# Two attention + feed-forward layers: batch 1's residual rows loaded straight into the feed-forward layer's token places

## What was changed

Batch 1's residual tiles are issued first of the prefetch, ahead of batch 0's tiles and the weights, all 8 into places of their own: the feed-forward layer's places 8 to 15. The sums stay there; the store to x1 (x3) and the reload for batch 1 are gone. The statistics of all 16 tiles, the scales of batch 0 and the first two normalizations move into the output stage. TensorE waits for the last add before the feed-forward layer. The places in SBUF are laid out anew.

```diff
-        F1 = ffn_layer(1, x1, x2, ((0, 9472, 10496, 14592, 30720),
...
+        F1 = ffn_layer(1, x1, x2, ((39936, 25088, 26624, 28672, 26112, 30720),
+                                   [DM * k for k in range(15)] + [24064]))
...
-        def ffn_prefetch(sp, F):
+        def rest_loaded(eng, F, t):
+
+            if t < 4:
+                eng.wait_ge(dma["xo"][t], (48, 96)[F["n"] - 1])
+            else:
+                eng.wait_ge(dma["fw"][t - 4], 16 * F["n"])
+
+        def ffn_prefetch(sp, F, rest):
 
             s = F["s"]
+            for t in range(NT):
+                sp.dma_start(F["x"][NT + t], rest[SEQ + t * P:SEQ + t * P + P, :]).then_inc(dma["xo"][t] if t < 4 else dma["fw"][t - 4], 16)
+            for t in range(NT):
+                sp.dma_start(F["x"][t], F["src"][t * P:t * P + P, :]).then_inc(s["x"][t // 4], 16)
             for c in range(4):
                 sp.dma_start(F["W"][:, 2 * c:2 * c + 2, :].rearrange("p k n -> p (k n)"),
                              I["f_w"][:, 2 * c * NCOL:2 * (c + 1) * NCOL]).then_inc(s["w"], 16)
-            ffn_x_in(sp, F, 0, NT)
...
         def ffn_sync(sp, F):
             s = F["s"]
-            ffn_x_in(sp, F, NT, NTOK)
...
+        def ffn_beside_output(dve, F, ch, t):
+
+            step, inv_sqrt, scales, norm = ffn_steps(dve, F, ch)
+            ffn_stats(dve, F, ch, NT + t)
+            if 2 <= t <= 5:
+                ffn_stats(dve, F, ch, 2 * t - 4)
+                ffn_stats(dve, F, ch, 2 * t - 3)
+            if t == 6:
+                scales(0)
+                norm(0)
+                norm(1)
...
             dve.wait_ge(s["misc"], 48)
-            scales(0)
-            norm(0)
-            norm(1)
+            scales(1)
             for t in range(NTOK):
                 if t + 2 < NTOK:
                     norm(t + 2)
-                if 1 <= t <= 4:
-                    ffn_stats(dve, F, ch, NT + 2 * t - 2)
-                    ffn_stats(dve, F, ch, NT + 2 * t - 1)
...
-                if t == 5:
-                    scales(1)
...
                 if b + 1 == BATCH:
-                    ffn_prefetch(sp, F1)
+                    ffn_prefetch(sp, F1, x_in)
+                    break
...
+            pe.wait_ge(a["o_free"], 16 * BATCH)
...
-                    dve.wait_ge(a["xo"][t % 4], 16 * (2 * b + t // 4 + 1))
+                    if b + 1 < BATCH:
+                        dve.wait_ge(a["xo"][t % 4], 16 * (t // 4 + 1))
+                    else:
+                        rest_loaded(dve, F1, t)
...
-                        x = a_EX[:, t % 4, c * 512:c * 512 + 512]
+                        rows = a_EX[:, t % 4, :] if b + 1 < BATCH else F1["x"][NT + t]
+                        x = rows[:, c * 512:c * 512 + 512]
                         dve.tensor_tensor(x, x, bank[:, n % 2, :], ALU.add).then_inc(a["o_free"], 1)
                     if b + 1 == BATCH:
-                        ffn_stats(dve, F1, f_ch[0], t)
+                        dve.wait_ge(a["o_free"], 16 * b + 2 * t + 2)
+                        ffn_beside_output(dve, F1, f_ch[0], t)
```

More of the change, by code:

```diff
@@ L166, in ffn_layer @@
             F["x0"] = 64 * (n - 1)
-            w, lb, xx, rows, work = places[0]
+            w, lb, xn, xT, rows, work = places[0]
             F["W"], F["B"] = part(w, KT, NCOL), part(lb, DM)
-            F["xn"], F["xT"] = part(xx, 2, DM), part(xx + 2 * DM, 2, KT, P)
+            F["xn"], F["xT"] = part(xn, 2, DM), part(xT, 2, KT, P)
             F["row"], F["gw2T"] = part(rows, 3 * HID + E), part(rows + 104, E)
@@ L184, in ffn_layer @@
             return F
-        F1 = ffn_layer(1, x1, x2, ((0, 9472, 10496, 14592, 30720),
[L187 to L194, removed]
-        def ffn_prefetch(sp, F):
+        F1 = ffn_layer(1, x1, x2, ((39936, 25088, 26624, 28672, 26112, 30720),
+                                   [DM * k for k in range(15)] + [24064]))
+        F2 = ffn_layer(2, x3, out2, ((16384, 49184, 42016, 0, 50208, 4096),
+                                     [25856 + DM * k for k in range(12)] + [45088 + DM * k for k in range(4)]))
+        def rest_loaded(eng, F, t):
[4 more added lines that the diff above has]
+        def ffn_prefetch(sp, F, rest):
             s = F["s"]
+            for t in range(NT):
+                sp.dma_start(F["x"][NT + t], rest[SEQ + t * P:SEQ + t * P + P, :]).then_inc(dma["xo"][t] if t < 4 else dma["fw"][t - 4], 16)
+            for t in range(NT):
+                sp.dma_start(F["x"][t], F["src"][t * P:t * P + P, :]).then_inc(s["x"][t // 4], 16)
             for c in range(4):
@@ L339, in ffn_stats @@
             s = F["s"]
-            if t % 4 == 0:
+            if t < NT and t % 4 == 0:
                 dve.wait_ge(s["x"][t // 4], F["x0"] + 64)
@@ L349, in ffn_stats, with ffn_steps @@
                 dve.tensor_scalar(F["ve"][:, half_of], F["mv"][:, half_of, 1], LN_EPS, None, ALU.add).then_inc(s["ln_var"], 1)
-        def ffn_vector(dve, F, ch):
+        def ffn_steps(dve, F, ch):
             s = F["s"]
@@ L374, in norm, with ffn_vector @@
                                   ALU.subtract, ALU.mult).then_inc(s["x_norm"], 1)
+            return step, inv_sqrt, scales, norm
+        def ffn_beside_output(dve, F, ch, t):
[8 more added lines that the diff above has]
+                norm(1)
+        def ffn_vector(dve, F, ch):
+            s = F["s"]
+            step, inv_sqrt, scales, norm = ffn_steps(dve, F, ch)
             def row(k, n, w=HID):
@@ L473, in ffn_pool @@
                 pool.wait_ge(s["ln_sd"], b + 1)
[L474 to L478, removed]
+            for c in range(F_QUARTERS):
+                pool.wait_ge(s["h_var"], c + 1)
+                pool.tensor_tensor(F["vb"][:, 4 * c:4 * c + 4], F["va"][:, 4 * c:4 * c + 4], halves[:, 0:4],
+                                   ALU.pow).then_inc(s["h_sd"], 1)
+                pool.wait_ge(s["h_sd"], c + 1)
         with ExitStack() as of_a:
@@ L1323, in build @@
                  roped=[sem(f"B_roped{m}") for m in range(2)], ot_st=[sem(f"B_otst{k}") for k in range(2)])
-        A_SLOT, A_TILE = 2 * BATCH * 16, BATCH * 16
+        A_SLOT, A_TILE, A_OUT, A_REST = 2 * BATCH * 16, BATCH * 16, 32, 48
         FILLS = [("x", 0, t, k) for t in range(NT) for k in range(2)]
@@ L1424, in batt_sync @@
                 if b + 1 == BATCH:
-                    ffn_prefetch(sp, F2)
+                    ffn_prefetch(sp, F2, x2)
+                    break
                 for t in range(NT + B_EX):
@@ L1432, in batt_sync @@
                         if u >= 0:
-                            sp.wait_ge(q["out"][u % 4], A_SLOT + 16 * (2 * b + u // 4 + 1))
+                            sp.wait_ge(q["out"][u % 4], A_OUT + 16 * (2 * b + u // 4 + 1))
                         sp.dma_start(b_EX[:, t % B_EX, :], x2[b * SEQ + t * P:b * SEQ + t * P + P, :]).then_inc(q["xo"][t % 4], 16)
@@ L1437, in batt_sync @@
                 for k in range(4):
-                    sp.wait_ge(q["out"][k], A_SLOT + 16 * (2 * b + 2))
+                    sp.wait_ge(q["out"][k], A_OUT + 16 * (2 * b + 2))
         def batt_tensor(pe):
@@ L1630, in batt_tensor @@
                         transposes(b + 1, t)
+            pe.wait_ge(q["o_free"], 16 * BATCH)
         def batt_scalar(act):
@@ L1704, in batt_scalar @@
                             for c in range(4):
-                                act.wait_ge(q["out"][c], A_SLOT + 16 * 2 * b)
+                                act.wait_ge(q["out"][c], A_OUT + 16 * 2 * b)
                         exps(it, s)
@@ L1846, in batt_vector @@
                 for t in range(NT):
-                    dve.wait_ge(q["xo"][t % 4], A_SLOT + 16 * (2 * b + t // 4 + 1))
+                    if b + 1 < BATCH:
+                        dve.wait_ge(q["xo"][t % 4], A_REST + 16 * (t // 4 + 1))
+                    else:
+                        rest_loaded(dve, F2, t)
                     for c in range(2):
@@ L1850, in batt_vector @@
                         dve.wait_ge(q["o_full"], n + 1)
-                        x = b_EX[:, t % B_EX, c * 512:c * 512 + 512]
+                        rows = b_EX[:, t % B_EX, :] if b + 1 < BATCH else F2["x"][NT + t]
+                        x = rows[:, c * 512:c * 512 + 512]
                         dve.tensor_tensor(x, x, S_bank[:, n % 2, :], ALU.add).then_inc(q["o_free"], 1)
                     if b + 1 == BATCH:
-                        ffn_stats(dve, F2, f_ch[1], t)
+                        dve.wait_ge(q["o_free"], 16 * b + 2 * t + 2)
+                        ffn_beside_output(dve, F2, f_ch[1], t)
                     if b + 1 < BATCH:
```

## The computation

```python
x = x + attn_a(layernorm(x), Wq, Wk, Wv, Wo)          # top-128 masked causal attention, 32 heads of 32
x = x + ffn(layernorm(x), weight, lora_A, lora_B, gw1, gb1, ...)
x = x + attn_b(layernorm(x), Wq, bq, ..., Wo, bo)     # causal attention with biases
x = x + ffn(layernorm(x), ...)                        # the same feed-forward weights again

# attention ends with   out @ Wo.T (+ bo)
# ffn: h = xf @ gw1.T + gb1; gates = relu(LN(h)*gamma+beta) @ gw2.T + gb2
#      top 2 of 8 experts, softmax, weight 0 for an expert that over 768 tokens chose (per choice)
#      out = xf @ weight.T + ((xf @ lora_A) * w) @ lora_B / 16
```

## Where the time went without the edit

| What | us |
|---|---|
| median of 3 runs | 6182.64 |
| the profiled execution's own time | 6182.54 |
| its span | 6180.7 |
| TensorE busy | 4604.0 (74%) |
| VectorE busy | 4086.3 (66%) |
| TensorE's output stage of batch 1, attention A | 3405.6 to 3542.6 |
| the same, attention B | 5689.9 to 5844.4 |
| first transposes of feed-forward 1 and 2 | 3548.8 and 5850.7 |

### One profiled run, no edit

The page is one execution under the profiler, slowest core; times in us unless marked ns, Lnnn a source line. Parts: engine busy times, 40 slices in busy tenths (PEclk is TensorE's granted clock), DMA queues, the critical chain, the costliest instruction groups (busy, mean ns, idle before and its releaser), DMA issues. The chain is left out here.

```text
span 6180.7 us, 77390 instructions
## 1 busy us (share of the span) xinstructions
PE 4604.0 (74%) x28836; PEld 2597.3 (42%) x28836; DVE 4086.3 (66%) x9293; ACT 2494.2 (40%) x5579; POOL 983.9 (16%) x725
## 2 busy tenths in 40 slices
PE   5615676666585666776665799589997989997898
PEld 2303343333333333333333354355563455554354
DVE  5989888898816888888897122576664366664123
ACT  3614666666604666666666000123332023333000
POOL 1101100111001111101110000333431234421000
PEclk7656666666696666666666899699999989998999
DMA  1000000000030000000000400200003100003201
GB/s 48 8 1 9 9 9 4 9 9 4 32 100 22 9 9 9 10 7 7 9 4 33 162 11 23 90 14 28 23 20 105 49 24 23 21 23 105 101 0 55
DMA packets 99582, 190.60 MB, mean 31 GB/s; under 512 B 8690, under 2 KB 58482, under 8 KB 98164
## 3 DMA queue, kind: packets, MB, share of 16 engines
q1 hardware_dynamic: 99188, 185.49, 8.6%
HBM read 135.13 MB, written 50.33 MB: 30 GB/s over the span
## 5 line engine op out<-in xcount | busy, mean ns | idle before, releaser
L918 ACT ACTIVATE junk<-a_arena 128x1024 bf16<-128x1024 f32 (+6 forms) x1792 | 1458.2, 815 | 385.2 <-DVE a_arena L1070 350.4
L742 PE MATMUL bank<-KS,QS 96*128 96x512 f32 (+2 forms) x704 | 344.1, 572 | 538.7 <-DVE a_arena L1010 264.1
L784 PE MATMUL bank<-QS,KS 97*128 97x512 f32 x576 | 404.3, 702 | 294.8 <-ACT a_arena L926 294.8
L1799 DVE TENSOR_REDUCE b_arena<-bank 128x1 f32<-128x512 f32 (+3 forms) x768 | 408.1, 555 | 316.0 <-PE bank L1490 179.8
L926 ACT ACTIVATE a_arena<-bank 128x512 f32<-128x512 f32 x576 | 327.4, 591 | 606.0 <-PE bank L789 518.1
L1686 ACT ACTIVATE b_arena<-bank 128x512 f32<-128x512 f32 (+3 forms) x768 | 339.6, 491 | 511.1 <-PE bank L1518 267.3
L1264 POOL TENSOR_TENSOR a_arena<-a_arena,halves 128x4 f32<-128x4 f32 (+1 forms) x64 | 118.3, 1848 | 2499.1 <-DVE a_arena L1028 2499.1
L809 PE MATMUL bank<-a_arena 128*32 128x128 f32 x4608 | 335.9, 404 | 239.4 <-DVE a_arena L1152 237.1
L1881 POOL CAST QK_B<-b_arena 32x1024 fp32r<-32x1024 f32 x256 | 418.2, 1634 | 558.7 <-DVE b_arena L1782 523.9
L241 PE MATMUL bank<-f_all 128*128 128x512 f32 x1024 | 483.4, 594 | 0.0
L1010 DVE TENSOR_SCALAR_CACHE_REDUCE a_arena<-bank 128x1024 f32<-128x1024 f32 (+6 forms) x448 | 356.5, 823 | 112.1 <-PE bank L743 82.5
(11 more groups left out here) (231 smaller groups left out, 8645.7 us busy)
## 6 DMA issues: line engine op xcount, KB each, us to landing
b_arena<-in_b_w SPq DMA_DIRECT2D x48, 512.0 KB, 3.2
a_arena<-n_L_attn_a_hidden_states SPq DMA_DIRECT2D x32, 512.0 KB, 3.7
f_all<-x SPq DMA_DIRECT2D x32, 512.0 KB, 12.2
b_arena<-x SPq DMA_DIRECT2D x32, 512.0 KB, 4.3
f_all<-in_f_w SPq DMA_DIRECT2D x8, 1184.0 KB, 10.6
a_arena<-in_a_wq SPq DMA_DIRECT2D x16, 512.0 KB, 3.5
ot<-a_arena SPq DMA_DIRECT2D x128, 64.0 KB, 1.7
a_arena<-in_a_wo SPq DMA_DIRECT2D x16, 512.0 KB, 7.2
```

The source lines that it names most:

```text
L742: pe.matmul(dst[:, c:c + w], q, keys[:, c:c + w], start=True, stop=(c + w < n))
L784: pe.matmul(dst.rearrange("p (h n) -> p h n", h=HG), a_KS[0:97, par, kt * P:kt * P + P], a_QS[0:97, par, :, i * P:i * P + P], start=True, ...
L918: act.activation(a_junk[:, m % 2, 0:n], a_S[:, K % 2, where], ACT.Sign, bias=a_t[:, K % 2, k, x:x + 1], scale=-1.0, accum_out=a_acc[:, K % ...
L1799: dve.tensor_reduce(mxp[:, p, x:x + 1], S_bank[:, n % 2, 0:w], mybir.AxisListType.X, ALU.max).then_inc(q["s_free"], 1)
```

## Forecast, written ahead of the run

TensorE was taken to set the pace in batch 1's output stages, with two idle times each. 40.8 + 4 + 10.6 + 3 = about 58 us, taking 6182.6 to about 6124 us, range 6114 to 6138.

## Timing with the edit

The kernel now needs 0.92% less time.

| | before | after |
|---|---|---|
| median, us | 6182.44 (4 runs) | 6128.99 (4 runs, 6125.3 to 6129.58) |
| ratio, 95% interval | | 0.9908 [0.9893, 0.9923] |
| span of the profiled execution, us | 6180.7 | 6127.8 |
| read from / written to HBM, MB | 135.13 / 50.33 | 126.74 / 41.94 |
| mean granted clock of TensorE | 0.785 | 0.788 |

What follows compares the result with a forecast made beforehand.

Steps and rivals of the forecast that it cites:

- TensorE's pauses: Batch 1's two output stages: idle 20.77 and 19.96 us awaiting the first residual tile, predicted to vanish; 40.8 us.
- slow restarts: Matmuls after the pause in each output stage: 9.06 us for 16 records against 7.1; about 2 us per stage, 4 in all.
- the two boundaries: Output stage into feed-forward, both layers: TensorE's wait falls from 6.2 to about 0.9 us, giving 10.6 us.
- transposes at full speed: First 16 transposes of each feed-forward layer: up to 1.7 us per layer, perhaps 3 us in all.
- Store and reload: Feed-forward loop: removed store, reload and statistics lie beside TensorE's products and give nothing.
- The margin: Attention A: first residual load issued about 3412.3, landing some 7 us later, before TensorE's second half ends at 3422.6.
- the faster matmuls after them: Output stages after the removed pauses: the slow restart goes too, about 2 us per stage, 4 us in all.
- the start of the feed-forward layers: First 16 transposes of each feed-forward layer may run at full speed; perhaps 3 us in all.

## Looking back

### Why the prediction was right

- **The main cause: the order of the loads.** It gave 46.4 us by itself, where the whole change gave 53.5. The forecast said that TensorE's pauses after two halves of the output (20.77 us in attention A, 19.96 us in attention B) came from the first residual tile queued behind the feed-forward weights and batch 0's tiles, and would vanish. They fell to 0.25 us and to nothing. The kernel before with the order of the loads alone changed took 6138.75 us against 6185.18 us in the same set of runs, 46.4 us less. The changed kernel with the residual issued last took 6173.39 us, 44.4 us more than the 6128.99 us of the changed kernel (from another set of runs, in which the kernel before was 2.7 us faster), with pauses of 22.6 and 20.1 us; in the profiles the two output stages with the start of the feed-forward layer took 45.8 us more. Forecast for this part, slow restarts included: 45 us.
- **VectorE's moved work.** The forecast gave 10.6 us to the two boundaries into the feed-forward layers and some 3 us to transposes at full speed. The gaps went from 6.20 and 6.28 us to 0.78 us each, 10.9 us together. With VectorE's work put back in its old order the changed kernel took 6142.99 us, 14.0 us more, and in the profiles the two output stages with the start of the feed-forward layer took 15.0 us more. That includes a new pause of 1.74 us, so the sum of 13.6 us was about right. The 3 us for transposes at full speed came out by luck: it was to be up to 1.7 us per layer, but from the first transposes to the third tile's, feed-forward 1 gained 2.57 us (20.80 to 18.23) and feed-forward 2 only 0.26 us (20.17 to 19.91).
- **Store and reload.** The forecast said that they give nothing. With both put back, and the HBM traffic again at 135.13 MB read and 50.33 MB written, the changed kernel took 6126.77 us against 6128.99 us. Saying "kept in SBUF, so faster" of this change would have named the wrong cause.
- **Restart at the half clock.** The granted clock was 0.51 in the first 5.9 us after the old pause in attention A and 1.00 in the 93.2 us behind them; it was 0.57 and 0.67 in the pauses themselves. After the change it was 1.00 from 3414.2 us on, through the stage, the gap of 0.7 us and the first feed-forward products. At feed-forward 2 the full clock did not last: after a gap of the same 0.78 us the first 8 transposes ran at 1.00 (5797.8 to 5799.2 us), but the granted clock was 0.55 from 5799.2 to 5803.0 us, and the second 8 took 1.76 us instead of 1.06. By the windows view of before and then of after, around attention A's stage (columns: stretch; its length, TensorE's busy time and records; granted clock, share of DMA, GB/s):

```profile
3422.60:3443.30 20.70, 0.00 (x0) 0.57 1.02 408
3443.40:3449.30 5.90, 5.90 (x7) 0.51 0.67 240
3449.40:3542.60 93.20, 93.20 (x218) 1.00 0.15 55
3542.70:3548.80 6.10, 0.00 (x0) 0.67 0.50 180
3548.90:3555.40 6.50, 6.50 (x20) 0.53 1.02 406
```

```profile
3426.40:3522.60 96.20, 96.20 (x224) 1.00 0.31 127
3522.70:3523.40 0.70, 0.00 (x0) 1.00 0.00 0
3523.50:3536.00 12.50, 12.17 (x47) 1.00 0.00 0
```

  The Trainium skill, page "TensorE: Matmul & The Clock Gate", section "Part 1: The HAM clock gate (the "warmup" mystery)", says that the clock has two levels, 1.2 and 2.4 GHz; the stretches at 0.51 and at 1.00 agree.
- **The margin was thinner than forecast.** The first residual tile was expected 3 us ahead of the end of TensorE's second half in attention A. VectorE began to add it at 3425.45 us, 0.6 us before that end (3426.04): its load was issued 8.0 us after the stage began, where 6.7 us were assumed, and the add began 6.8 us later. The add itself takes 0.69 us, so the wait did not quite vanish: the 0.25 us are what the margin fell short.
- **Why 6129 and not 6124.** The output stages with the start of the feed-forward layer gave 33.0 + 27.8 = 60.8 us in the profiles, more than the 58 us forecast. Term by term: the pauses gave 40.5 us (forecast 40.8), the faster matmuls after them 2.9 + 1.9 = 4.8 (forecast 4), the boundaries 10.9 (10.6), the start of the feed-forward layers 2.8 (3). Another 1.6 us is in no term and is not the change's: the first 32 records of attention A's stage took 16.96 us before and 15.38 after, because the clock was at half for longer at its start (0.53 from 3405.6 to 3412.0 us, against 0.60 from 3410.6 to 3414.2).
- **What came back elsewhere.** 7.9 us were lost outside these stretches, which takes the 6121.8 us that the gain alone would give to the measured 6129. The forecast had no term for it; two misses of opposite sign partly cancel. 5.0 us of it lie in attention A, ahead of any changed wait: batch 1's output stage began at 3405.62 us in the profile of before and at 3410.66 in that of after, and batch 0's output stage, 1,700 us earlier, already at 1729.62 and 1734.97. The code up to there is the same, and the changed kernel with store and reload put back began at 3404.66, so the runs do not tie it to the change; what makes attention A end later is open. The other large part, 2.6 us, came back between the two stages (2120.32 to 2122.92 us). The kernel before with the order alone changed, whose feed-forward loop is the old one, took 2123.12 us there, and the changed kernel with the residual issued last 2124.70. One profile of before does not tell whether its 2120.32 is chance; that stays open too.

### What to carry to other kernels

When a queue issues in one order what several consumers need at different times, put first what the engine on the critical path needs first: here the 512 KB that TensorE waited for stood behind 9.6 MB, half of it weights that in feed-forward 1 were first used at 3552.4 us, 130 us after TensorE had stopped, and that cost 20 us twice. Moving a load forward moves another back, so also move the work that would wait for the other one, or an in-order engine passes the wait on (1.74 us here). Less traffic is worth something only where someone waits for it.

### What the runs showed of the hardware beyond this

- A pause costs more than its length: the 20.77 us pause of attention A was followed by 7 records in 5.9 us at 0.51 of the clock (218 records took 93.2 us at 1.00, so 3.0 us for 7), and after the 6.20 us gap the first 16 transposes took 3.80 us against 1.09 + 1.06 us in the changed kernel: some 4.5 us more in all.
- After a gap as short as 0.78 us the clock may fall or not: before feed-forward 1 it stayed at 1.00, before feed-forward 2 of the same execution it was 1.00 for the next 1.4 us and then 0.55 for 3.8 us. With the residual issued last it stayed at 1.00 after the same gap in both layers. No run here shows what decides.
- A load waits for what was issued ahead of it on the same queue: with the residual first VectorE could add it 6.8 us after its issue at 3418.65, and with it last, behind 9.6 MB (issue at 3426.89), at 3446.95, 20.1 us after. The Trainium skill, page "DMA: Bandwidth & Descriptors", section "Queues, rings and completion order", says that each DMA engine takes a ring's descriptors in ring order; the two runs agree. It adds that completion is not first in, first out for the engine that issues; no run here shows that.
- 16.8 MB of stores and reloads beside TensorE's products cost it nothing that these runs can measure (6126.77 against 6128.99 us).
